# One-hot tiles of the weighted gathering stage: four single-item compares in place of one compare for four items

## The diff under test

In the weighted sum the four one-hot tiles of a group are written by four `tensor_scalar` compares of a 128x128 tile of column numbers with one number per partition. Before, one `tensor_tensor` compare wrote all four (128x512), with both its operands broadcast views. Only the last of the four raises the semaphore `picked`. `one_hots` stays in use in the stage of the maxima.

```diff
             def picks(i, q):
-                one_hots(nc, g, pick, i, q * GU, GU).then_inc(picked, 1)
+                for u in range(q * GU, (q + 1) * GU):
+                    m = vec.tensor_scalar(pick[:, u, :], g["iota"][:, :], g["LO"][:, ds(i * U + u, 1)], None, ALU.is_equal)
+                m.then_inc(picked, 1)
```

## What the kernel has to compute

```python
Wh = (h @ W.T + b).reshape(N, HEADS, HEAD_DIM)          # N = 6250, HEADS = 4, HEAD_DIM = 64
e = leaky_relu(alpha_src[idx_i] + alpha_dst[idx_j], 0.2)
m = segment_max(e, idx_i, num_segments=N)
ex = exp(e - m[idx_i])
denom = segment_sum(ex, idx_i, num_segments=N)
att = ex / denom[idx_i]
out = segment_sum(att[:, :, None] * Wh[idx_j], idx_i, num_segments=N)
```

## The kernel as it stood

| what | us |
|---|---|
| median of 3 runs | 23155.67 |
| lowest and highest of them | 23152.48, 23183.51 |
| span of the profiled execution | 23141.9 |
| TensorE matmuls, busy | 18698.2 (81% of the span) |
| TensorE weight loads, busy | 14253.0 (62%) |
| VectorE, busy | 11630.1 (50%) |
| ScalarE, busy | 8321.5 (36%) |
| GpSimd, busy | 7751.8 (33%) |
| weighted sum: first and last start of a gather | 7276.8 and 9491.5 |
| weighted sum: first and last start of a message matmul | 7298.0 and 9511.0 |

### One profiled run, no edit

How to read it: one execution, slowest core, us unless ns; L and a number is a source line. 1 busy time by engine, 2 the same in 40 slices (tenths; PEclk the granted TensorE clock), 3 DMA queues, 4 the chain that set the end, 5 groups by cost and what they waited for, 6 DMA issues and landing times. The chain is left out here.

```text
span 23141.9 us, 1177012 instructions
## 1 busy us (share of the span) xinstructions
PE 18698.2 (81%) x481492; PEld 14253.0 (62%) x481597; DVE 11630.1 (50%) x42071; ACT 8321.5 (36%) x40155; POOL 7751.8 (33%) x12838
## 2 busy tenths in 40 slices
PE   0000555578888777899999999999999999999998
PEld 0000333353334666588888888888888888888886
DVE  6600333347776555555555555555555555555555
ACT  0000000028885111144444444444444444444443
POOL 4776777517777777300000000000000000000000
PEclk9999777789999888899999999999999999999999
DMA  1001333300001333300000000000000000000000
GB/s 38 1 1 34 100 105 105 72 13 2 2 2 40 99 99 99 90 2 2 2 2 2 2 2 2 2 2 2 2 2 2 2 2 2 2 2 2 2 2 13
DMA packets 371799, 554.40 MB, mean 24 GB/s; under 512 B 178954, under 2 KB 256174, under 8 KB 370350
## 3 DMA queue, kind: packets, MB, share of 16 engines
q0 software_dynamic: 263728, 455.21, 7.6%
q1 hardware_dynamic: 108030, 98.71, 1.3%
HBM read 493.23 MB, written 60.22 MB: 24 GB/s over the span
## 5 line engine op out<-in xcount | busy, mean ns | idle before, releaser
L1315 PE MATMUL banks<-ls_xp,ls_sel 128*128 128x64 f32 x37500 | 5512.4, 283 | 73.4 <-DVE ls_w L1382 10.4
L1302 POOL TENSOR_TENSOR ls_d<-ls_tf,ls_cell 128x2 f32<-128x2 f32 x6250 | 1233.9, 197 | 12029.8 <-ACT ls_tf L1346 12029.8
L1315 PEld LDWEIGHTS banks<-ls_xp,ls_sel 128*128 128x128 f32 x37500 | 4657.7, 191 | 844.0 <-issue 188.8
L1330 PE MATMUL banks<-ls_w,ls_ht 128*2 128x64 f32 x200000 | 3933.3, 219 | 0.0
L472 PE MATMUL banks<-ag_rows,ag_pick 128*128 128x256 f32 x3328 | 1208.4, 527 | 3113.9 <-DMA ag_rows<-y_table,ag_idx 3088.9
L1388 DVE STREAM_TRANSPOSE ls_f_cols<-banks 128x64 f32<-128x64 f32 x6250 | 1559.1, 249 | 3355.8 <-PE banks L1324 3355.8
L1346 ACT ACTIVATE ls_tf<-ls_f_cols 128x2 f32<-128x2 f32 x6250 | 1281.3, 205 | 5279.7 <-DVE ls_f_cols L1388 5279.7
L1330 PEld LDWEIGHTS banks<-ls_w,ls_ht 128*2 128x2 f32 x200000 | 3095.4, 85 | 0.0
L472 PEld LDWEIGHTS banks<-ag_rows,ag_pick 128*128 128x128 f32 x3328 | 832.7, 262 | 3489.0 <-DMA ag_rows<-y_table,ag_idx 2486.8
L1335 PE MATMUL banks<-ls_w,ls_ht 128*2 128x64 f32 x100000 | 2536.2, 219 | 0.0
L1324 PE MATMUL banks<-ls_w,ls_ht 128*1 128x64 f32 x100000 | 2522.0, 218 | 0.0
(11 more groups left out here) (292 smaller groups left out, 20587.1 us busy)
## 6 DMA issues: line engine op xcount, KB each, us to landing
ag_rows<-y_table,ag_idx POOLq DMA_INDIRECT x1664
mx_rows<-alpha_dst_table,mx_idx POOLq DMA_INDIRECT x1664
at_rows<-wh_table,at_idx POOLq DMA_INDIRECT x1664
projections<-xp_out SPq DMA_DIRECT2D x49, 512.0 KB, 2.6
rec_table<-st_rec,st_idx POOLq DMA_INDIRECT x1563, 2.1
ls_xp<-projections SPq DMA_DIRECT2D x1250, 20.0 KB
rec_table<-zero POOLq DMA_DIRECT2D x5, 2496.0 KB, 23.0
rec_part<-rec_table SPq DMA_DIRECT2D x5, 2496.0 KB, 20.4
```

The lines of the kernel that those rows point to most:

```text
L1315: x = nc.tensor.matmul(bank[:, 0:HD], sel[:, u, :], xp[:, b, lo:lo + HD], start=True, stop=False)
L1330: m = nc.tensor.matmul(banks_ig[s][32 * j:32 * j + 2, 0:HD], ht[:, v, c, 1 - r:3 - r], w[:, c, j, lo:lo + HD], start=False, stop=(r, c) == ...
```

## On the chip

About level: a run takes 0.34% less time than it did.

The changed kernel takes 23074.74 us, the median of 7 runs, beside 23152.48 us for the kernel before, also 7 runs. The ratio is 0.9966, with a 95% interval of 0.9955 to 0.9977: 53 to 104 us less, 78 us by the medians. One of the seven runs of the changed kernel took 24314.86 us at a granted clock of 0.81, beside 0.96 in the other six, and the ratio leaves it out. The span of the profiled execution fell from 23141.9 to 23070.8 us, by 71.1 us.

What follows compares the result with a forecast made beforehand. The prediction took GpSimd's gathers and their fixed issue gaps to bound the weighted gathering stage. It took 67 us of removed hold-ups from 23155.7 us, with VectorE's extra work free, for 23089 us, range 23050 to 23145 us.

Steps and rivals of the forecast that it cites:

- GpSimd sets the pace, and VectorE counts only where it delays it.: Weighted gathering stage: over 2000 us, gathers take 1538.7 us and mostly issue gaps 461.2 us; VectorE waits 762.0 us.
- The compare of two SBUF tensors holds a gather that starts within it.: Weighted sum: a gather starting 0.23 us into the 0.68 us four-item compare takes 1.27 us instead of 0.95 us.
- A hold of 0.32 us, once in each of 208 half turns, makes 67 us.: Weighted sum, 1664 gathers at 16 per half turn: removing one 0.32 us hold-up per half turn saves 67 us.
- With one SBUF tensor per compare the hold-up should vanish.: Weighted sum: with four tensor_scalar compares the 0.32 us hold-up goes, as a first-stage gather among such compares took 0.96 us.
- Four compares cost VectorE about 1.1 us.: One-hots of the weighted sum: about 1.1 us for 0.69 us, 0.4 us more twice per half turn.
- The wait for rows swallows the extra work.: VectorE's wait ahead of message products, 762.0 us over 189 half turns, 4.0 us each, covers the longer compares and later softmax.
- The prediction's way to a slower kernel: Chain behind the weighted sum's compares is tight: 170 us comes out, less 67 us, about 23260 us; slower by over 0.2%: 0.07.
- What the stage saves reaches the end in full.: End of the weighted sum: the next stage starts only when this one ends, so all 67 us reach the end.

## Looking back

### Why the prediction was right

The main cause of the 78 us (interval 53 to 104) is that GpSimd's gathers, which set the pace of the weighted sum, are hardly held any more by VectorE's one-hot compare. Gathers that start within the compare took 1.238 us on average before and 0.960 us after, beside 0.947 us undisturbed. Over the 1664 gathers that is 67.6 us of hold before and 5.2 us after. Two properties of the new compares share the gain: four short compares that still read both operands from SBUF left 28 us of hold, so about 40 of the 62 us come from the shorter instruction and about 23 from its kind, with one tensor and a number per partition.

**GpSimd sets the pace, and VectorE counts only where it delays it.** Right. GpSimd was busy or in its fixed gap of 0.31 us the whole time before, after and even with every compare done twice, where 0.89 us more work in each of 416 groups left VectorE with 1.6 us of waiting per half turn.

**The compare of two SBUF tensors holds a gather that starts within it.** Shown by exchanging one operand alone: with the column numbers read from PSUM the same 0.68 us compare, 0.23 us ahead of a gather, left that gather at 0.95 us, and the kernel took 23060.29 us, 0.9967 of before. Four short compares with both operands in SBUF, as long together as the change's and at the same place, made it 1.07 us and kept a part of the gain (0.9986 of before, the gathers' span 41 us shorter). The Trainium skill (SBUF — State Buffer, Who interferes with whom) says that a VectorE instruction with two SBUF inputs contends with a GpSimd instruction that reads SBUF, and that one with at most one SBUF input, outside the modes that use both ports, does not. By that rule the compare with one operand in PSUM should hold nothing, and the trace agrees: 0.946 us over 218 gathers.

**A hold of 0.32 us, once in each of 208 half turns, makes 67 us.** Right in size. A half turn has two groups, each with its compare. Of the some 170 half turns counted, 168 had a gather caught by the compare of the second group, for 0.318 us on average; the first group's added 23 gathers and 2.0 us. The gathers' span fell by 59.5 us in one pair of profiles and by 67.0 us in the other. That it is one of the two groups was also shown by changing the second group alone: 0.9975 of before, the gathers' span 62 us shorter.

**With one SBUF tensor per compare the hold-up should vanish.** Nearly, and not for that reason alone. The prediction rested on one gather of the plain sum that took 0.96 us among compares with numbers per partition; in the same 21 us of that trace another took 0.98 us, and between 3000 and 5000 us 93 of the 229 gathers that start in such compares took 0.96 us or more, up to 1.06 us. In the changed kernel such a compare holds a gather too, but only one that starts up to 0.24 us ahead of the compare's end, and so for at most 0.10 us: 73 of 343 gathers, 1.006 us on average. That is the 5.2 us that are left.

**Four compares cost VectorE about 1.1 us.** Too high: 0.89 us. The estimate was taken from the first gathering stage, whose compares also multiply by a second number per partition. It had no effect on the sum.

**The wait for rows swallows the extra work.** Right as to throughput: the wait per half turn fell from 4.0 to 3.2 us, and the outcome did not depend on more. But the reasoning behind it was incomplete as a general rule: with every compare done twice the wait was still not used up, and the kernel nevertheless lost the whole gain (0.9999 of before). The message product had slid onto the starts of gathers and held them for 82 us in place of 44 us, which is 38 of the 43 us by which the gathers' span grew. The prediction's way to a slower kernel, in which the compares' extra time comes out in full (about 23260 us), did not occur there either.

**What the stage saves reaches the end in full.** Borne out: from the stage's first gather to the LSTM's first copy of the history the time fell by 65.0 us in one pair of profiles and by 75.3 us in the other.

The forecast was 23089 us and the measured median is 23074.74 us, 14 us less. Of these, 3 us are the kernel before, whose median is 23152.48 us over 7 runs in place of the 23155.67 us over 3 from which the forecast set out. The other 11 us lie inside the measured interval, and the gathers' span does not explain them: the profile outside it differs by 12 us in one pair and 14 us in the other, in different places (14.4 us more ahead of the stage and 19.8 us less in the LSTM in the first, the stretches before and behind the gathers in the second); what makes these up stays open.

### What to carry to other kernels

Where GpSimd issues indirect gathers back to back, look at what each VectorE instruction reads and how long it is: two tensors from SBUF hold a gather that starts in it until that instruction ends, here for up to 1.05 us; a short compare with one tensor and a number per partition held for at most 0.10 us; and with one operand in PSUM nothing was held. Cutting a long instruction into short ones can already help, as a gather gets in between two of them. The price is not the overlap's share but its phase, so sort the gathers by what VectorE does at their start and add up the excess; it is read from the trace in full before anything is changed. Work that VectorE's wait swallows can still cost, by sliding such an instruction onto the starts.

### What the runs showed of the hardware

- A gather is sensitive only shortly after its start. A compare that ran within the later part of a gather cost nothing: in the kernel before, one from 8404.14 to 8404.83 us overlapped a gather from 8403.64 us that took 0.95 us. The delay is the time from the gather's start to the end of VectorE's instruction less about 0.12 us: 2.00 us for a gather that began 1.18 us ahead of a message product's end (0.95 + 1.18 - 0.12 = 2.01). In the kernel before all 417 gathers that started in a message product or a wide compare already running fit this within 0.01 us.
- The instruction has to begin first. In the kernel before, 14 message products began between 0.01 us before and 0.12 us after a gather's start; these gathers took 0.942 to 0.947 us.
- The hold is that of one instruction, not of a run of them: four 0.22 us compares back to back let the gather in after 0.12 us.
- VectorE gives way too, though by little: its message product, 1.225 us as a rule, took 1.25 and 1.27 us the two times in the changed kernel that a gather began within 0.02 us of its start, and a short compare took 0.30 us in place of 0.28 us where one began 0.04 us into it (each from its own start to its end, which overlap).
- The Trainium skill, in the section named above, tells of a probe in which this kind of instruction, a `tensor_tensor`, did not stall a DMA that GpSimd issues. For these indirect gathers the measurement is otherwise: 1.238 us in place of 0.947 us.
- The same section says that a `tensor_scalar` can enter a mode that takes both ports. No run here shows in which mode the change's compares ran; the 73 gathers that they held, by up to 0.10 us, beside none with the operand in PSUM, would fit it.
